# First expert slots: order of slot 0's first layer and slot 1's turning, place of Gelu's table load and of the scales

### What does this kernel compute?

```python
x = x + gnn(layernorm(x), edge_index, W, att_src, att_dst, bias, gamma, beta)
xt = layernorm(x)
top_p, top_idx = top_k(softmax(xt @ Wr + br), 2)
xe = layernorm(xt)[None] * ln_g[:, None] + ln_b[:, None]
h = gelu(einsum('end,edh->enh', xe, W1) + b1[:, None], approximate=False)
y = einsum('enh,ehd->end', h, W2) + b2[:, None]
x = x + sum over the two chosen experts of weight * y
```

### Which lines change?

Four things move. TensorE turns slot 1 after the first half of slot 0's first layer instead of ahead of it. ScalarE runs a one-column Gelu (and with it the load of Gelu's table) ahead of the first slot's copy, and copies slot 1's rows after the first half of slot 0's Gelu instead of ahead of it. VectorE makes the columns of scales in edge batch 104, after that batch's scores and weight pieces, instead of in the expert stage; and `columns(0)` comes before slot 0's split, `columns(1)` after it. The two helpers `across` and `chain` move with `vector_columns`, unchanged.

```diff
--- before.py
+++ after.py
@@ -891,6 +891,7 @@
         W_AT = EB * 3 * PICK
         B1_AT = W_AT + EB * HEADS
         assert W2_AT + NE * W_STEPS + 1 < BATCHES
+        COLUMNS_AT = W2_AT + (NE - 1) * W_STEPS + TOP_AT + 2
 
         def w1_step(b):
             return divmod(b - W1_AT, W_STEPS) if b >= W1_AT else (-1, -1)
@@ -1084,6 +1085,26 @@
                 vector_w2_lo(e, ee, step - HI_AT - 1)
 
 
+        def across(ap, n):
+            return ap.bitcast(F32).rearrange("p (x a) -> p x a", a=1).broadcast_to([P, NE, n])
+
+        def chain(e, made):
+            vector_order.of(made)
+            e.wait_ge(vector_order.sem, vector_order.n)
+
+        def vector_columns(e):
+            e.wait_ge(vector_order.sem, vector_order.n)
+            chain(e, e.scalar_tensor_tensor(h_bound[:, :], w1_top[:, :, 0], float(D), w1_top[:, :, 1], ALU.mult, ALU.add))
+            vector_order.of(vector_powers(e, SH, slice(0, NE), h_bound[:, :]))
+            e.wait_ge(vector_order.sem, vector_order.n)
+            e.wait_ge(w1_scaled, NE)
+            e.wait_ge(w2_scaled, NE)
+            vector_order.of(e.tensor_single_scalar(expert_cols[:, :, PRE_COL:PRE_COL + 1], across(unscale[:, SW1, :], 1),
+                                                   1.0 / X_SCALE, ALU.mult))
+            vector_order.of(e.tensor_copy(expert_cols[:, :, HS_COL:HS_COL + 1], across(scale[:, SH, :], 1)))
+            vector_order.of(e.tensor_tensor(expert_cols[:, :, Y_COL:Y_COL + 1], across(unscale[:, SH, :], 1),
+                                            across(unscale[:, SW2, :], 1), ALU.mult))
+
         def tiles(g):
             return slice(g * NG, (g + 1) * NG)
 
@@ -1192,6 +1213,8 @@
                 score(b)
                 vector_w1(e, b)
                 vector_w2(e, b)
+                if b == COLUMNS_AT:
+                    vector_columns(e)
                 if b + 1 < BATCHES:
                     sum_picks(b + 1)
                 messages_and_adds(b)
@@ -1357,26 +1380,6 @@
 
         def wait_x1(e, g):
             e.wait_ge(x1_made, (g + 1) * NG)
-
-        def across(ap, n):
-            return ap.bitcast(F32).rearrange("p (x a) -> p x a", a=1).broadcast_to([P, NE, n])
-
-        def chain(e, made):
-            vector_order.of(made)
-            e.wait_ge(vector_order.sem, vector_order.n)
-
-        def vector_columns(e):
-            e.wait_ge(vector_order.sem, vector_order.n)
-            chain(e, e.scalar_tensor_tensor(h_bound[:, :], w1_top[:, :, 0], float(D), w1_top[:, :, 1], ALU.mult, ALU.add))
-            vector_order.of(vector_powers(e, SH, slice(0, NE), h_bound[:, :]))
-            e.wait_ge(vector_order.sem, vector_order.n)
-            e.wait_ge(w1_scaled, NE)
-            e.wait_ge(w2_scaled, NE)
-            vector_order.of(e.tensor_single_scalar(expert_cols[:, :, PRE_COL:PRE_COL + 1], across(unscale[:, SW1, :], 1),
-                                                   1.0 / X_SCALE, ALU.mult))
-            vector_order.of(e.tensor_copy(expert_cols[:, :, HS_COL:HS_COL + 1], across(scale[:, SH, :], 1)))
-            vector_order.of(e.tensor_tensor(expert_cols[:, :, Y_COL:Y_COL + 1], across(unscale[:, SH, :], 1),
-                                            across(unscale[:, SW2, :], 1), ALU.mult))
 
         def stage3_loads(e):
             for to, of in ((bias_col, bias), (gamma_col, gamma), (beta_col, beta)):
@@ -2020,11 +2023,9 @@
             e.wait_ge(experts_known, 1)
             for i in range(2):
                 e.wait_ge(rows_stored[i], (STORED[0], ROWS_STORED)[i])
+            columns(0)
             split_input(0)
-            vector_columns(e)
-            e.wait_ge(vector_order.sem, vector_order.n)
-            for s in range(2):
-                columns(s)
+            columns(1)
             for s in range(FS + 1):
                 if s + 1 < FS:
                     split_input(s + 1)
@@ -2049,13 +2050,13 @@
                                            ident[:, :])
                 made.then_inc(rows_turned, 1)
 
-            def hidden(s):
+            def hidden(s, halves):
                 q, w = s % 2, width(s) * P
-                if s % EL == 0:
+                if s % EL == 0 and halves[0] == 0:
                     load_experts(e, s)
                 expert = bass.ds(expert_regs[e.engine, s], 1)
                 e.wait_ge(xe_lo_made, s + 1)
-                for h in range(2):
+                for h in halves:
                     i = 2 * s + h
                     if i >= 2:
                         e.wait_ge(hidden_made, i - 1)
@@ -2090,13 +2091,15 @@
                 e.wait_ge(rows_stored[i], (STORED[0], ROWS_STORED)[i])
             turn(0)
             e.wait_ge(experts_known, 1)
-            for s in range(FS + 1):
+            hidden(0, (0,))
+            turn(1)
+            hidden(0, (1,))
+            for s in range(1, FS + 1):
                 if s + 1 < FS:
                     turn(s + 1)
                 if s < FS:
-                    hidden(s)
-                if s:
-                    output(s - 1)
+                    hidden(s, (0, 1))
+                output(s - 1)
 
         def scalar_ffn(e):
             def copy_input(s):
@@ -2106,13 +2109,16 @@
                     e.wait_ge(hidden_done, 2 * (s - 1))
                 e.activation(xe[:, q, 0:KD, 0:w], turned_rows(s), ACT.Copy).then_inc(xe_hi_made, 1)
 
+            e.activation(table_seed[:, :], ones[:, 0:1], ACT.Gelu)
             copy_input(0)
             for s in range(FS):
                 w = width(s) * P
-                if s + 1 < FS:
+                if 0 < s and s + 1 < FS:
                     copy_input(s + 1)
                 e.wait_ge(cols_set, s + 1)
                 for h in range(2):
+                    if s == 0 and h == 1:
+                        copy_input(1)
                     i = 2 * s + h
                     e.wait_ge(hidden_done, i + 1)
                     if i >= HR:
```

### Where does the old version spend its time?

The page is one execution under the profiler, slowest core; times in us unless marked ns, Lnnn a source line. Parts: engine busy times, 40 slices in busy tenths (PEclk is TensorE's granted clock), DMA queues, the critical chain, the costliest instruction groups (busy, mean ns, idle before and its releaser), DMA issues.

```text
span 1914.8 us, 37627 instructions
## 1 busy us (share of the span) xinstructions
PE 1680.9 (88%) x10798; PEld 1177.1 (61%) x10798; DVE 1394.5 (73%) x3802; ACT 1106.1 (58%) x2385; POOL 1216.6 (64%) x1157
## 2 busy tenths in 40 slices
PE   6679898998988989889898888845999999999997
PEld 5445554554545545445454544633989889888896
DVE  6686877877778777787777878897666666666664
ACT  3555676767667666676666765773343443434443
POOL 1377777777777777777777777202556666566653
PEclk9889899999999999998999999977999999999999
DMA  8655446455564555645555444592233323323222
GB/s 282 212 147 145 123 141 166 121 154 158 142 167 119 155 158 142 167 121 154 156 145 163 125 130 113 191 346 103 46 49 50 53 46 55 49 47 54 48 44 35
DMA packets 124146, 240.41 MB, mean 126 GB/s; under 512 B 25064, under 2 KB 82996, under 8 KB 122772
## 3 DMA queue, kind: packets, MB, share of 16 engines
q0 software_dynamic: 62800, 147.76, 32.8%
q1 hardware_dynamic: 51816, 80.51, 12.8%
q10 hardware_dynamic: 9340, 9.73, 1.5%
HBM read 195.47 MB, written 43.30 MB: 125 GB/s over the span
## 4 chain that ended last, share of the span: by engine, by line
PE 44%; POOL 25%; DVE 11%; issue 10%; DMA 7%; ACT 1%; DVEq 1%; POOLq 0%; ACTq 0%; SPq 0%
POOL gather_ring L1115 24%; PE bank L2067 15%; PE bank L2084 14%; PE bank L1240 7%; DMA gather_ring<-node_table,src_slot 4%; PE bank L1206 4%; DVE acc L1139 2%; PE bank L720 1%; PE bank L2048 1%; DVE gather_ring L1167 1%; DVE piece_max L1074 1%; DVE feat L1408 1%; DMA raw_idx<-src_pad,edge_tile_i 1%; ACT r_ring L1392 1%; PE bank L975 1%
## 5 line engine op out<-in xcount | busy, mean ns | idle before, releaser
L1115 POOL DMA_INDIRECT gather_ring<-node_table,src_slot x879 | 838.2, 954 | 268.1 <-issue 254.7
L1206 PE MATMUL bank<-ones 128*128 128x512 bf16 x1787 | 562.0, 395 | 75.4 <-ACT gather_ring L1281 64.1
L1240 PE MATMUL bank<-gather_ring,onehot 128*128 128x264 f32 x1758 | 569.1, 407 | 49.6 <-DVE gather_ring L1167 49.0
L1240 PEld LDWEIGHTS bank<-gather_ring,onehot 128*128 128x128 f32 x1758 | 298.7, 196 | 258.6 <-DVE gather_ring L1167 214.2
L1139 DVE TENSOR_TENSOR acc<-acc,bank 128x264 f32 x879 | 370.4, 421 | 22.7 <-PE bank L1240 21.2
L1167 DVE TENSOR_TENSOR gather_ring<-gather_ring,bank 128x256 f32<-128x256 f32 x879 | 362.1, 412 | 0.3 <-ACT bank L1280 0.3
L2152 POOL DMA_INDIRECT out_rows<-y,token_idx x105 | 201.8, 1922 | 219.6 <-DMA out_rows<-y,token_idx 155.3
L1206 PEld LDWEIGHTS bank<-ones 128*128 128x128 bf16 x1787 | 171.9, 100 | 223.2 <-issue 102.8
L2121 ACT ACTIVATE hid<-bank,cols 128x256 f32<-128x256 f32 (+1 forms) x448 | 209.8, 550 | 141.6 <-PE bank L2067 138.6
L2067 PE MATMUL bank<-xe,w_hi 128*128 128x256 f16 (+1 forms) x1792 | 284.3, 267 | 0.6 <-ACT hid L2121 0.5
L2084 PE MATMUL bank<-w,hid_hi 128*128 x1680 | 278.3, 273 | 0.0
(11 more groups left out here) (315 smaller groups left out, 1963.2 us busy)
## 6 DMA issues: line engine op xcount, KB each, us to landing
w_stage<-in_L_ffn_W SPq DMA_DIRECT2D x16, 1024.0 KB, 7.9
dst_row<-dst_rows SPq DMA_DIRECT2D x110, 128.0 KB, 3.5
gather_ring<-node_table,src_slot POOLq DMA_INDIRECT x879
w_split<-w_out SPq DMA_DIRECT2D x32, 256.0 KB
w<-w_split SPq DMA_DIRECT2D x8, 1024.0 KB, 9.4
node_table<-acc ACTq DMA_DIRECT2D x24, 264.0 KB
r_ring<-in_x_lanes SPq DMA_DIRECT2D x7, 896.0 KB, 6.7
xt<-in_x_lanes SPq DMA_DIRECT2D x24, 256.0 KB, 4.7
```

Of the source, the lines that this page charges most:

```text
L1115: e.indirect_dma_start(out=gather_ring[:, b % GB, j, :], out_offset=None, in_=node_table, in_offset=bass.IndirectOffsetOnAxis(ap=src_slot[ ...
L1206: e.matmul(to[:, :].rearrange("p (k n) -> p k n", k=2), halves[:, 0:P], halves.rearrange("p (a n) -> p a n", a=1).broadcast_to([P, 2, 2 * ...
L1240: e.matmul(bank[AGG[s % len(AGG)]][:, 0:ROW], onehot[:, b % OHB, j, :], gather_ring[:, b % GB, j, :], start=True, stop=True).then_inc(summ ...
```

### How fast was the old version?

| What | Value |
| --- | --- |
| Median of the runs | 1916.98 us |
| Span of the profiled execution | 1914.8 us |
| TensorE (PE) busy | 1680.9 us, 88% |
| VectorE (DVE) busy | 1394.5 us, 73% |
| GpSimd (POOL) busy | 1216.6 us, 64% |
| ScalarE (ACT) busy | 1106.1 us, 58% |
| Granted TensorE clock, 1317 to 1323 us and 1323 to 1325.4 us | 0.50 and 0.51 |
| Granted TensorE clock, 1325.4 to 1329 us | 1.00 |

### What happened to the run time?

The kernel needs nearly the same time, 0.2% less.

Over 14 runs each, the kernel after took 1913.69 us (1911.93 to 1917.03) and the kernel before 1917.2 us (1914.7 to 1920.4). The ratio is 0.998, with an interval of 0.9973 to 0.9987: at 1917.2 us that is 3.8 us less, between 2.5 and 5.2. The interval spans 0.13% to 0.27%, so whether the gain is over or under 0.2% stays open. The profiled execution has a span of 1912.1 us, against 1914.8 before.

What follows compares the result with a forecast made beforehand. TensorE was taken to bound the expert stage, waiting at its start for gathered rows, slot 1's rows and the first Gelu, then running without a gap. Sum: 1916.98 - 2.9 + 0.2, about 1914.3 us; range 1913.2 to 1915.8.

Steps and rivals of the forecast that it cites:

- no change beyond 0.2% the likeliest: Whole kernel: a time within 0.2% of the kernel before, chance 0.85; faster by more 0.12, slower by more 0.03.
- Order and table load, said to be worth 2.9 us: Start of the expert stage: slot 1's products start at 1327.6 instead of 1330.5, 2.9 us earlier.
- The mis-sized term is the clock's: Slot 0's first half: clock 0.5 for 3 us (14 of 24 products), the other 10 take 1.1 us; ends at 1324.0.
- That the two belong together: Start of the expert stage: one 2.9 us gain counted from early first-half products and a Gelu of 1.95 us without table load.
- The scales' move, charged with 0 to 0.5 us: Edge batch 104: 2.1 us of VectorE's scales move there and delay its messages, at a cost of 0 to 0.5 us.
- The step on the wait: Two batches after edge batch 104: VectorE waited 2.67 us for gathered rows, used to justify the scales' small charge.
- the step from "absorbed" to "nothing changes": Edge stage: with that wait, and indirect DMAs needing only sums of four batches back, the scales' move costs 0 to 0.5 us.
- Expected to be kept to the end: Expert stage: TensorE runs without a gap from its second slot on, so slot 1's earlier start, 2.9 us, lasts to the end.
- The strongest way to the other side: Edge and expert stages: scales' 2.1 us reach the end, clock rises at 1325.4, early products bring 1 us; about 1918.1 us.

### Why was the prediction right, and where its sum was not?

The prediction of 1914.3 us, no change beyond 0.2% the likeliest, held: 1913.69 us, by the medians 3.5 us or 0.18% less, where 2.7 us were forecast. Two of its terms were wrong in size, one of them in sign as well. That the sum came so close is partly luck: one term was 0.6 to 1.1 us too favourable, the other about 2.3 us too unfavourable.

- **Main cause.** By the traces the gain has two parts of about equal size. The new order of slot 0's work and the earlier load of Gelu's table together shorten the start of the expert stage, from slot 0's turning to slot 1's first product, by 1.8 to 2.3 us. Unforeseen, the delay that the scales put into edge batch 104 (2.1 us of VectorE's work) shortens the way from that batch's scoring to slot 0's turning by 2.1 us. Over both stretches the kernel took 188.3 us before and 184.4 after (184.35 in a second trace); with the order alone 188.3, with the table load alone 187.8, with both of these 187.4, with the scales' move alone 188.7. The timed runs show the whole and the first part: ratio 0.998 (0.9973 to 0.9987) with all of the change, 0.9987 (0.9978 to 0.9996) with the scales left in the expert stage. They do not tell these two apart, so the share of the scales rests on the traces.
- **Order and table load, said to be worth 2.9 us: right in kind, too large.** From the start of slot 0's turning to slot 1's first product it was 13.20 us before, 10.90 and 11.22 in two traces after, and 11.44 with the scales put back. As forecast, TensorE's own work and no longer Gelu set the start of slot 1's products. The mis-sized term is the clock's. The prediction let the first half of slot 0's layer reach full clock 3 us after its start and take 4.1 us; the clock was 0.5 until 4.4 us after it, and the half took 4.76 us, 5.09 in the second trace. With spare products ahead of the stage the first half took 3.5 us and the stretch 9.67.
- **That the two belong together, which the prediction took for granted, shows in the chains; in size they mostly add.** The order alone saves 0.56 us, since the table load of 1.28 us then lies between the first half and Gelu. The table load alone saves 0.8 us, since TensorE is then busy with slot 0's second half until 12 us of the stretch. Both together save 1.8, so 0.4 us are due to their meeting, in single traces; two traces of one and the same kernel differed by 0.3. Timed, each alone could not be told from the kernel before (0.9998 and 1.0, each to within 0.0009).
- **The scales' move, charged with 0 to 0.5 us: wrong in sign.** The step on the wait was right: VectorE's wait of 2.67 us for gathered rows, two batches later, took up the delay of 2.1 us. It was also right that the scales cost nothing where they had been: with them put back, the first Gelu still waited for TensorE. What failed is the step from "absorbed" to "nothing changes". The way from batch 104 to slot 0's turning took 175.1 to 175.9 us in four traces without the delay and 173.1 to 173.7 in five with it, also where the scales were made a second time in their old place. So the delay shortens the way, by 2.1 us in the mean (175.52 to 173.38).
- **How a delay saves time.** VectorE's multiplications of 1792 elements a partition hold a gather that meets them up until 0.8 us after their end. Four such meetings cost 5.07 to 6.01 us without the delay and 4.16 to 4.72 with it. The other 1.05 us (39.4 against 38.35 from VectorE's first to its last sum in the residual stage) are TensorE's clock: after the same wait of 3.3 us five tiles ran at 0.5 in the four traces without the delay, and about three in the five with it.
- **Why the move alone is not clearly faster.** In its trace the 2.1 us are spent again in the old order: the stretch from slot 0's turning to slot 1's first product grew from 13.20 to 15.07 us, and to 14.21 with the scales made twice, mostly because the first half ran at half clock for longer. Both kernels had a ratio of 0.9997 with 1 inside the interval. With the new order the first half is nearly all at half clock in either case (4.76 to 5.1 us), so little more can be lost there. That the delay itself keeps the clock down longer in the old order is not shown: it is one trace of each kernel.
- **Expected to be kept to the end: kept, as far as the traces tell.** From slot 1's first product to the last one it took 572.6 us before, 573.2 and 573.4 in two traces after, and 573.0 with the table load alone, which has the old order; a loss of some tenths is within what kernels of either order show.
- **The strongest way to the other side** had the scales' 2.1 us reach the end in full and the clock rise as late as before. The first did not come; the clock rose 2.4 us earlier in the trace, at about 1322.97 instead of 1325.37, of which 1.33 was the earlier start of slot 0's turning.

Open: why the clock falls later, relative to the work, in kernels with the delay. Read from the granted clock in stretches of 0.5 us, it fell 1.1 to 1.2 us ahead of the residual stage's first product behind the wait in the four traces without the delay, and between 0.2 us ahead of it and 1.05 us behind it in the five with it. The earlier waits of TensorE differ between the two kinds, but no run changed these alone.

### What carries over to other kernels?

A table load and a reordering that each leave the other's wait in place can vanish in the spread of the runs when they are tried one at a time (0.8 and 0.56 us here); read the chain for what takes over, and try them together. Work of 2 us that is put where an engine waits anyway is free for that engine, but it still shifts every later meeting with its neighbours: check what it shares with them (here VectorE's long multiplications and GpSimd's gathers) before its price is set to zero. For changes of some us, follow a stretch between two events from trace to trace; here the way from batch 104 to slot 0's turning repeated to 0.8 us within either kind of kernel, where single runs differed by 5. Trace the kernel more than once, though: the start of the expert stage differed by 0.3 us between two traces of the same kernel.

### What did the runs show of the hardware?

- GpSimd's issue of an indirect DMA, 0.95 us, took 1.67 to 2.67 us where it met VectorE's `tensor_tensor` of 128x1792 (2.02 us, both inputs in SBUF), and ended 0.8 us after it in all 36 meetings looked at. The Trainium skill (GPSIMD Engine Reference, 1. Specifications) says that GpSimd shares its SBUF interfaces with VectorE and contends with instructions of two SBUF inputs; the traces agree.
- TensorE's granted clock fell from 1.0 to 0.5 (2.4 to 1.2 GHz) within a wait of 4.7 us, and within a wait of 3.3 us or up to 1.05 us behind its end. When it fell and rose was not the same for the same wait, yet it repeated: the residual stage took 39.38 to 39.42 us in four traces and 38.32 to 38.37 in five. The Trainium skill (TensorE: Matmul & The Clock Gate, What's actually happening) says that the monitor behind the clock runs freely and isn't reset when a kernel starts, so that the point of change varies. The traces agree in part: the first half of slot 0's layer took 4.76 and 5.09 us in two traces of the same kernel, but the number of slow tiles in the residual stage went with what the kernel had done before, in nine traces of nine.
